# Two linear sides of 1024 x 5120 with small layers behind: one pass of the last layers, 12 blocks of the first tile loaded elsewhere, the first side's last tile in two loads

### What does this kernel compute?

```python
# wfts, bfts: (1024, 5120) f32; stm: (1024, 1); ft_w: (4, 5120); l1_w: (8, 8); l2_w: (1, 8)
w = einsum('bf,of->bo', wfts, ft_w) + ft_b
b = einsum('bf,of->bo', bfts, ft_w) + ft_b
acc = stm * concatenate([w, b], axis=1) + (1.0 - stm) * concatenate([b, w], axis=1)
l1_x = clip(acc, 0.0, 1.0)
l2_x = clip(einsum('bi,oi->bo', l1_x, l1_w) + l1_b, 0.0, 1.0)
return einsum('bi,oi->bo', l2_x, l2_w) + l2_b
```

### Which lines change?

Tile 0 of the first side is loaded without its last 12 blocks. These come after tile 2's load, for rows 0 to 63 in 8 loads of eight rows to their own place, and after tile 3's load, for rows 64 to 127 in 16 loads of four rows to a buffer of their own on partitions 0 to 63; partitions 64 to 127 of the old place are zeroed, and the moved rows have matmuls of their own. The first side's last tile comes in two loads. The last layers are done once, for all tiles, at the end. PE's matmuls ahead of time on the second side (24 blocks of six tiles) become 48 matmuls whose result isn't used; 32 blocks of the second side's first half are kept for the time in which the second half's pieces arrive, and for 30 blocks of the second half all eight tiles are multiplied together.

```diff
+LOW_STEP, OWN, OTHER = 4, 8, 4
+LOW_BLOCKS = 12
+LOW_FIRST = BLOCKS - LOW_BLOCKS
+HALF_P = P // 2
+SIDE_P = OTHER * LOW_STEP
+LOW_QUARTERS = HALF_P // Q
...
-SPREAD = ((0, 20), (20, 20), (40, 20), (60, 10), (70, 10))
-STEPS = (*((FIRST_PIECES - 1 + i, first, blocks, 0, HALF_T) for i, (first, blocks) in enumerate(SPREAD)),
+KEPT = ((1, 48, 8), (3, 56, 8), (4, 64, 8), (5, 72, 8))
+SPREAD = ((30, 15), (45, 15), (60, 10), (70, 10))
+STEPS = (*((FIRST_PIECES + i, first, blocks, 0, HALF_T) for i, (first, blocks) in enumerate(SPREAD)),
+         (FIRST_PIECES + HALF_T, *RANGES[0], 0, TILES),
          *((FIRST_PIECES + (i + 1) * HALF_T, first, blocks, HALF_T, HALF_T)
-           for i, (first, blocks) in enumerate(RANGES)))
+           for i, (first, blocks) in enumerate(RANGES) if i > 0))
...
-AHEAD_B, AHEAD_T = 24, 6
+WARM, WARM_T = 24, 5
...
-GN = Q
+GN = 2 * Q
...
+        moved = sb("moved", [HALF_P, 2, LOW_BLOCKS * Q])
...
         @block.sync
             for half in range(2):
+                part = slice(half * HALF_F, HALF_F if half == 0 else LOW_FIRST * Q)
+                sp.dma_start(rows[0][:, 0, part], feats[0][:, 0, part]).then_inc(first_loaded[half], 16)
+            for t in range(1, TILES - 1):
+                sp.dma_start(rows[t // HALF_T][:, t % HALF_T], feats[0][:, t]).then_inc(row_loaded[t - 1], 16)
+                if t == 2:
+                    for q in range(LOW_QUARTERS):
+                        for r in range(LOW_STEP):
+                            p = q * Q + r
+                            own = slice(p, p + (OWN - 1) * LOW_STEP + 1, LOW_STEP)
+                            sp.dma_start(rows[0][own, 0, low_part], feats[0][own, 0, low_part]).then_inc(low_loaded, 16)
+                if t == 3:
+                    sp.wait_ge(moved_zeroed, 1)
+                    for a in range(2):
+                        for q in range(LOW_QUARTERS):
+                            for r in range(LOW_STEP):
+                                p = q * Q + r
+                                there = slice(p, p + (OTHER - 1) * LOW_STEP + 1, LOW_STEP)
+                                p += HALF_P + a * SIDE_P
+                                upper = slice(p, p + (OTHER - 1) * LOW_STEP + 1, LOW_STEP)
+                                sp.dma_start(moved[there, a], feats[0][upper, 0, low_part]).then_inc(moved_loaded, 16)
+            for half in range(2):
                 part = slice(half * HALF_F, (half + 1) * HALF_F)
-                sp.dma_start(rows[0][:, 0, part], feats[0][:, 0, part]).then_inc(first_loaded[half], 16)
-            for t in range(1, TILES):
-                sp.dma_start(rows[t // HALF_T][:, t % HALF_T], feats[0][:, t]).then_inc(row_loaded[t - 1], 16)
+                sp.dma_start(rows[1][:, HALF_T - 1, part], feats[0][:, TILES - 1, part]).then_inc(last_loaded[half], 16)
...
         @block.vector
+                if t == 2:
+                    dve.wait_ge(low_loaded, 16 * LOW_QUARTERS * LOW_STEP)
+                    part = rows[0][0:HALF_P, 0, low_part]
+                    nc.vector.transpose(part, part).then_inc(low_turned, 1)
+                if t == 3:
+                    dve.wait_ge(moved_loaded, 32 * LOW_QUARTERS * LOW_STEP)
+                    part = moved[:].rearrange("p a f -> p (a f)")
+                    nc.vector.transpose(part, part).then_inc(moved_turned, 1)
...
         @block.tensor
-            pe.wait_ge(tiles_turned, AHEAD_T)
-            multiply(0, 0, AHEAD_B, 0, AHEAD_T)
+            pe.wait_ge(tiles_turned, WARM_T)
+            with pe.Fori(0, WARM):
+                for j in range(2):
+                    nc.tensor.matmul(p_y[j * Q:(j + 1) * Q, 0:WARM_T * Q],
+                                     w_diag[:, j].rearrange("p q s o -> p (q s o)"),
+                                     raw[0][:, 0:WARM_T, j * Q:(j + 1) * Q], start=True, stop=True)
             pe.wait_ge(tiles_turned, TILES)
-            multiply(0, AHEAD_B, HALF_B // 2 - AHEAD_B)
-            multiply(0, 0, AHEAD_B, AHEAD_T, TILES - AHEAD_T)
+            multiply(0, 0, HALF_B // 2)
             pe.wait_ge(tiles_turned, TILES + 1)
-            multiply(0, HALF_B // 2, HALF_B // 2).then_inc(unit_done, 1)
...
+            multiply(0, HALF_B // 2, KEPT[0][1] - HALF_B // 2)
+            for pieces, first, blocks in KEPT:
+                pe.wait_ge(tail_turned, pieces)
+                multiply(0, first, blocks)
...
             for i, (pieces, *part) in enumerate(STEPS):
-                if i == X1_FIRST:
...
                 pe.wait_ge(tail_turned, pieces)
-                last = multiply(1, *part, last=i in (FIRST_DONE, len(STEPS) - 1), after=i > FIRST_DONE)
...
+                last = multiply(1, *part, last=i == len(STEPS) - 1)
             last.then_inc(b_summed, 1)
             pe.wait_ge(b_mixed, 1)
-            add_groups(1, 1, stop=True).then_inc(x1_sum, 1)
+            add_groups(1).then_inc(x1_sum, 1)
```

More of the change, by code:

```diff
@@ L34 @@
 FIRST_PIECES = 2 * HALF_T - 1
-SPREAD = ((0, 20), (20, 20), (40, 20), (60, 10), (70, 10))
-STEPS = (*((FIRST_PIECES - 1 + i, first, blocks, 0, HALF_T) for i, (first, blocks) in enumerate(SPREAD)),
+KEPT = ((1, 48, 8), (3, 56, 8), (4, 64, 8), (5, 72, 8))
+SPREAD = ((30, 15), (45, 15), (60, 10), (70, 10))
+STEPS = (*((FIRST_PIECES + i, first, blocks, 0, HALF_T) for i, (first, blocks) in enumerate(SPREAD)),
+         (FIRST_PIECES + HALF_T, *RANGES[0], 0, TILES),
          *((FIRST_PIECES + (i + 1) * HALF_T, first, blocks, HALF_T, HALF_T)
-           for i, (first, blocks) in enumerate(RANGES)))
-FIRST_DONE = len(SPREAD) - 1
-X1_FIRST, X2_FIRST, Y_FIRST = range(FIRST_DONE + 2, FIRST_DONE + 5)
-AHEAD_B, AHEAD_T = 24, 6
+           for i, (first, blocks) in enumerate(RANGES) if i > 0))
+WARM, WARM_T = 24, 5
 W_SPLIT = 8
@@ L119, in evaluate @@
         w_sums = sb("w_sums", [P, N])
[L120 to L126, removed]
+        moved = sb("moved", [HALF_P, 2, LOW_BLOCKS * Q])
+        x1 = sb("x1", [P, GN])
+        x2 = sb("x2", [P, GN])
+        y_out = sb("y_out", [PAIRS, GN])
         acc = [ps(f"acc{s}", [P, 512]) for s in range(SIDES)]
@@ L131, in evaluate @@
         p_l1w = ps("p_l1w", [P, 512])
-        p_x1 = [p_stm, ps("p_x1", [P, 512])]
-        p_x2 = [p_l1w, ps("p_x2", [P, 512])]
-        p_y = [p_cols, ps("p_y", [P, 512])]
+        p_x1 = ps("p_x1", [P, 512])
+        p_x2 = ps("p_x2", [P, 512])
+        p_y = ps("p_y", [P, 512])
         first_loaded = [sem(f"first_loaded{half}") for half in range(2)]
-        row_loaded = [sem(f"row_loaded{t}") for t in range(1, TILES)]
+        row_loaded = [sem(f"row_loaded{t}") for t in range(1, TILES - 1)]
+        last_loaded = [sem(f"last_loaded{half}") for half in range(2)]
         loaded = [sem(f"loaded{t}") for t in range(TILES)]
         tail_loaded = [sem(f"tail_loaded{k}") for k in range(len(PIECES))]
+        low_loaded = sem("low_loaded")
+        moved_loaded = sem("moved_loaded")
+        upper_zeroed = sem("upper_zeroed")
+        moved_zeroed = sem("moved_zeroed")
+        low_turned = sem("low_turned")
+        moved_turned = sem("moved_turned")
         small_in_place = sem("small_in_place")
@@ L162, in evaluate @@
         w_mixed = sem("w_mixed")
-        first_summed = sem("first_summed")
-        first_copied = sem("first_copied")
-        first_mixed = sem("first_mixed")
         b_summed = sem("b_summed")
         b_mixed = sem("b_mixed")
[L168 to L177, removed]
         x1_sum = sem("x1_sum")
@@ L184, in evaluate @@
         stored = sem("stored")
-        halves = out.rearrange("(h b r) o -> h b (r o)", h=2, r=Q)
+        by_pair = out.rearrange("(h b r) o -> b h (r o)", h=2, r=Q)
+        low_part = slice(LOW_FIRST * Q, BLOCKS * Q)
         rows = [x[:].rearrange("p (t h) f -> p t (h f)", h=2) for x in raw]
@@ L216, in _ @@
             sp.wait_ge(y_ready, 1)
-            sp.dma_start(halves[1], y_out[1][:]).then_inc(stored, 16)
-            sp.wait_ge(first_stored, 16)
+            sp.dma_start(by_pair, y_out[:].rearrange("b (h r) -> b h r", h=2)).then_inc(stored, 16)
             sp.wait_ge(stored, 16)
@@ L225, in _ @@
             nc.gpsimd.memset(part_row[:], 1.0 / NQ).then_inc(row_set, 1)
+            nc.gpsimd.memset(moved[:], 0.0).then_inc(moved_zeroed, 1)
+            pool.wait_ge(moved_zeroed, 1)
             nc.gpsimd.memset(w_diag[:], 0.0).then_inc(diag_zeroed, 1)
             pool.wait_ge(diag_zeroed, 1)
+            nc.gpsimd.memset(rows[0][HALF_P:P, 0, low_part], 0.0).then_inc(upper_zeroed, 1)
+            pool.wait_ge(upper_zeroed, 1)
             pool.wait_ge(small_in_place, SMALL_IN)
@@ L236, in _ @@
             nc.gpsimd.tensor_tensor(mixed[0][:], w_sums[:], mix[0][:], ALU.mult).then_inc(w_mixed, 1)
[L237 to L247, removed]
         @block.scalar
@@ L272, in _ @@
             nc.scalar.copy(w_sums[:], acc[0][:, 0:N]).then_inc(w_copied, 1)
[L273 to L282, removed]
         @block.vector
@@ L309, in _ @@
                         dve.wait_ge(first_loaded[half], 16)
```

(86 more changed lines are left out.)

### Where does the old version spend its time?

One profiled execution on the slowest core, in us unless ns is written; L12 is line 12 of the kernel. 1 busy time (PEld: TensorE's weight loads), 2 busy tenths in 40 slices (PEclk: granted clock), 3 DMA queues, 4 the chain that ended last, 5 costly groups with the idle time before them and its releaser, 6 DMA issues.

```text
span 109.7 us, 2657 instructions
## 1 busy us (share of the span) xinstructions
PE 52.9 (48%) x1236; PEld 44.6 (41%) x1236; DVE 91.7 (84%) x61; ACT 14.8 (13%) x20; POOL 8.1 (7%) x14
## 2 busy tenths in 40 slices
PE   0003920000039959000029995723989706998771
PEld 0004810000039958000029994702556305988550
DVE  0003599999999957989899999999999999999941
ACT  0404999900000000000000000010000000001000
POOL 8903000000000000000000000020000000001120
PEclk9999999999999999995555599679599985589999
DMA  3999999999999999999999999999999999999500
GB/s 71 388 432 466 418 426 455 418 440 448 388 455 426 431 440 396 446 418 411 422 422 418 417 429 420 426 417 429 412 412 411 412 406 405 397 396 387 166 4 1
DMA packets 6474, 42.20 MB, mean 385 GB/s; under 512 B 800, under 2 KB 2336, under 8 KB 4160
## 3 DMA queue, kind: packets, MB, share of 16 engines
q1 hardware_dynamic: 6368, 41.95, 92.4%
q10 hardware_dynamic: 96, 0.10, 0.3%
HBM read 42.04 MB, written 0.00 MB: 383 GB/s over the span
## 4 chain that ended last, share of the span: by engine, by line
DMA 53%; PE 25%; DVE 12%; SPq 4%; issue 3%; ACT 0%
DMA raw<-wfts 44%; PE acc L367 12%; PE acc L377 11%; DVE raw L304 9%; DMA raw<-bfts 9%; SPq L207 3%; DVE raw L313 3%; SPq L205 1%; PE p_x L403 0%; PE p_l1w L359 0%; PE p_x L410 0%; DVE mixed L327 0%; ACT b_sums L274 0%; PE p_y L417 0%; DVE y_out L335 0%
## 5 line engine op out<-in xcount | busy, mean ns | idle before, releaser
L313 DVE STREAM_TRANSPOSE raw<-raw 128x2560 f32<-128x2560 f32 x16 | 44.1, 2812 | 2.9 <-DMA raw<-wfts 2.9
L304 DVE STREAM_TRANSPOSE raw<-raw 128x2560 f32<-128x2560 f32 (+6 forms) x36 | 45.2, 1326 | 0.2 <-DMA raw<-bfts 0.2
L367 PE MATMUL acc<-raw,w_diag 128*32 128x128 f32 x640 | 23.9, 322 | 33.8 <-DVE raw L313 30.7
L367 PEld LDWEIGHTS acc<-raw,w_diag 128*32 128x32 f32 x640 | 22.4, 132 | 35.0 <-issue 21.2
L377 PE MATMUL acc<-raw,w_diag 128*32 128x128 f32 (+3 forms) x528 | 23.3, 339 | 10.0 <-DVE raw L304 8.9
L377 PEld LDWEIGHTS acc<-raw,w_diag 128*32 128x32 f32 x528 | 17.2, 127 | 15.8 <-DVE raw L304 10.5
L263 ACT COPY w_diag<-w_cols 32x640 f32<-32x640 f32 x8 | 10.4, 1349 | 0.2 <-DVE w_cols L288 0.2
L287 DVE COPY to_all<-small 32x128 f32<-32x128 f32 x1 | 0.2, 215 | 9.5 <-DMA small<-params 9.5
L272 ACT COPY w_sums<-acc 128x256 f32<-128x256 f32 x1 | 0.4, 372 | 49.9 <-PE acc L367 49.9
L342 PE MATMUL p_cols<-small,to_all 32*128 32x38 f32 x2 | 0.6, 402 | 9.9 <-DVE to_all L287 9.9
L236 POOL TENSOR_TENSOR mixed<-w_sums,mix 128x256 f32<-128x256 f32 x1 | 0.7, 724 | 62.0 <-ACT w_sums L272 62.0
(11 more groups left out here) (45 smaller groups left out, 14.4 us busy)
## 6 DMA issues: line engine op xcount, KB each, us to landing
raw<-wfts SPq DMA_DIRECT2D x7, 2560.0 KB, 30.7
raw<-bfts SPq DMA_DIRECT2D x9, 1280.0 KB, 21.1
raw<-bfts SPq DMA_DIRECT2D x6, 640.0 KB, 13.2
raw<-wfts SPq DMA_DIRECT2D x2, 1280.0 KB, 7.3
raw<-bfts SPq DMA_DIRECT2D x4, 480.0 KB, 16.7
raw<-bfts SPq DMA_DIRECT2D x4, 320.0 KB, 15.0
raw<-bfts SPq DMA_DIRECT2D x4, 240.0 KB, 12.2
raw<-bfts SPq DMA_DIRECT2D x4, 160.0 KB, 9.2
```

The source lines that it names most:

```text
L304: return nc.vector.transpose(part, part)
L313: nc.vector.transpose(part, part).then_inc(rows_turned, 1)
L367: done = nc.tensor.matmul(acc[0][j * Q:(j + 1) * Q, group * HALF_T * Q:(group + 1) * HALF_T * Q], w_diag[:, b].rearrange("p q s o -> p (q ...
```

### How long did it take before?

| what | value |
|---|---|
| time, median of 3 runs | 111.21 us (111.07 to 111.29) |
| the profiled execution's own time | 111.53 us |
| its span in the trace | 109.7 us |
| VectorE (DVE) busy | 91.7 us, 84% of the span, 61 instructions |
| TensorE (PE) busy | 52.9 us, 48%, 1236 instructions |
| memory traffic | 42.20 MB in 6474 packets, 800 of them under 512 B; mean 385 GB/s |
| queue of ScalarE (4 loads of 8 rows, 1 store of 16 rows) | 96 packets |
| 20 to 40 us | 428 GB/s, DVE busy 19.98 us |
| wait of VectorE for the first side's loads (L313) | 2.9 us in three waits, the longest 1.8 (before tile 5) |
| wait of VectorE for the second side's loads (L304) | 0.2 us in one wait, at 81.5 us |
| granted clock of PE, 90 to 95 us; 95 to 100 us; after | 0.50; 0.82; 1.00 |

### What was predicted before the run?

VectorE was taken as the bound, waiting for loads in the first side's last tiles and almost without gaps from 54.0 us. With 0.3 us off its end and 0.15 net behind it, 0.45 us off gave 110.75 us, range 110.1 to 111.5.

### Did it help?

Run time went up by 1.3%.

The changed kernel takes 112.69 us (112.44 to 112.74, five runs) against 111.21 us; the ratio is 1.0129, with a 95% interval of 1.0112 to 1.0147. It is slower, by about 1.45 us.

What follows compares the result with a forecast made beforehand.

Steps and rivals of the forecast that it cites:

- moving rows relieves eight transfer engines and so takes 0.3 us off the end of VectorE: First side's tile 0: eight engines lose 64 x 1,536 bytes, 0.46 us less some 0.07; VectorE ends 0.3 us earlier.
- the price of a small load: On the four engines that take 16 extra rows each: 0.9 us for bytes and as much for packets.
- strongest way to slower: Four engines' extra rows outweigh their lead at 48 us; tiles 5 and 6 land later, VectorE ends 0.4 us later: 111.5 us.
- who was late in the kernel before: End of transfers: half the engines busy until 103.5 to 104 us; the relief helps if the eight are the late ones.
- a load of n rows (four, eight) runs on n engines: Small loads: the 800 packets under 512 B fit eight rows on eight engines and four rows on four.
- the last tile in two loads: First side's last tile: its 0.5 us wait goes, VectorE meets the transfers again at 81.5 us; alone only 0.2 us gained.
- the end: After VectorE's last transposes: PE's last step saves 0.55 us, wider last layers cost about 0.13 and 0.27; net 0.15 saved.
- the granted clock: On PE: the warm-up and the kept blocks should hold the clock near 1.0, so PE does not fall behind.

### Why was the prediction wrong?

The prediction was 110.75 us, faster; the kernel takes 112.69 us, slower. The main cause is the moved rows: without them the changed kernel takes 111.50 us, and added alone to the kernel before they bring it from 111.21 to 112.31 us (0.8% slower, interval 0.5% to 1.1%). Their 24 small loads made four of the 16 transfer engines 2.6 us late, and every later load waited for these four.

**The step that failed: moving rows relieves eight transfer engines and so takes 0.3 us off the end of VectorE.** The trace records when each of the 16 transfer engines finishes its part of a load, by an increment of the load's semaphore. By these increments the relief is there, about as large as the bytes gave it (0.46 us): eight engines finished tile 4 of the first side at 33.25 us on the mean, where before the mean of all was 33.84 and that of the earliest eight 33.68. But a tile is ready when its last engine is (tile 4's last increment came at 36.50 us, and VectorE started on it at 36.53), and the small loads made others the last. A load of four rows runs on four engines, one row each, and all 16 such loads went to the same four, since just four increments are that late; these finished tile 4 at 36.4 us, where the latest of all had been at 34.1 in the kernel before. In every later load four increments close together come last. Tiles 5 and 6 landed 0.8 us later, the piece that gates the end of VectorE at 82.7 us instead of 81.7, and VectorE ended at 105.77 instead of 104.93 us: 0.84 us later, where 0.3 us earlier had been forecast.

**Mis-sized: the price of a small load.** The prediction named this as its strongest way to slower, with 0.9 us for bytes and as much for packets, and 111.5 us in all. The four engines ended tile 4 about 2.0 us behind the four that had only the loads of eight rows: 16 rows, 0.12 us each. In the trace a row of 1,536 bytes takes 65 ns and the semaphore's increment 9, so 50 ns of each are in no packet; what they are, no run shows. With four blocks moved in place of twelve, 512 bytes a row, the packet takes 27 ns, and yet the four were 1.84 us behind and the kernel took 112.90 us: on an engine that gets one row of a load of four, the load costs about 0.12 us with either size. The eight loads of eight rows, which moved no bytes to another engine, made the four that had only these 0.6 us late against the mean of before (34.44 against 33.84); against the eight spared engines (33.25) it is 1.2 us, 0.15 us a row. In all, the four with both kinds were 2.6 us late at tile 4 where the prediction's way to slower had 1.8, and VectorE ended 0.84 us later where it had 0.4.

**Misread: who was late in the kernel before.** In the windows half of the engines end at 102 us and half at 103.5 to 104. The prediction's relief was to help if the eight engines that lost rows were the late half. The increments show that there was no such half when the rows were moved. Until tile 4 all 16 engines were within 0.73 us. Then one after another fell 1.1 to 1.6 us back. There are nine packets of instructions of 16,384 bytes, on a queue of their own (0.15 MB and 0.5% of 16 engines' span on the page; 1.0 to 1.1 us each in the trace), and with each of the first eight the number of late engines rises by one, in a load then landing or in the next:

```
instruction packets begin at 38.3 45.5 60.6 66.8 73.3 83.7 89.9 100.3 103.9
before, tile 4       33.41 33.48 33.70 33.73 33.75 33.77 33.78 33.83 33.90 33.92 33.93 33.96 33.98 34.02 34.13 34.14
before, tile 5       39.50 39.58 39.81 39.83 39.85 39.86 39.88 39.92 40.00 40.01 40.02 40.06 40.08 40.12 40.22 41.79
before, tile 6       45.60 45.67 45.91 45.95 45.96 45.97 46.02 46.10 46.11 46.12 46.15 46.17 46.22 46.32 47.61 47.89
before, last piece  101.90 102.24 102.26 102.26 102.41 102.43 102.45 102.61 103.52 103.72 103.79 103.98 103.98 103.99 104.04 104.35
```

One engine is late at tile 5, two at tile 6, eight at the last piece, as many as such packets had ended by then. So the kernel before had no half that was slow throughout. When tiles 5 and 6 landed, one and two engines were late, by some 1.6 us: that was all the room that the engines which took the rows had, and they became 2.6 us late. The Trainium skill, "Runtime: NRT & Kernel Launch", section "Instruction fetch mechanics", states that an engine's program is fetched in blocks of 16 KiB by a DMA queue of its own; the size of these nine packets agrees. It calls the cost of crossing such a block "mostly hidden"; here the steps of 1.1 to 1.6 us above are not hidden from a kernel that waits for the latest transfer engine.

**Right: a load of n rows (four, eight) runs on n engines.** The packets under 512 B rose by 128. By increments: 64 for eight loads on eight engines, 64 for sixteen on four, 16 for the additional load of the last tile, less 16 for the store saved. The Trainium skill, "DMA: Bandwidth & Descriptors", section "Why a DMA increments its semaphore by 16 and not by 1", says that a DMA issued as these are, by SyncE, takes the largest number of engines, at most 16, that divides the slowest dimension of both its sides, and of the engines the lowest-numbered ones. The trace agrees with the number; which engines they are it doesn't record.

**Right in mechanism: the last tile in two loads.** The wait of 0.53 us went and came back at the second side's loads, as forecast. The 0.2 us that were to remain did not show: added alone it gave 111.31 us, a ratio of 1.0002 (0.9984 to 1.0019).

**Too hopeful: the end.** The single pass was to save 0.55 us on PE's last step and to cost 0.40 in wider layers. The cost was right: from the product to the store 2.43 us against 2.04. The saving was 0.25: VectorE waited 0.72 us for PE after its last transposes where it had waited 0.97, because the last step's ten instructions alone take 0.64 us from release to end, not the 0.36 that ten take in a run (30 took 1.07). And the kernels that kept the two passes, with the moved rows alone or the last tile split alone, also waited only 0.72 us in their profiles, so that this saving can't be put down to the single pass. The net is 0.13 us lost after VectorE's last transposes in the trace, and the kernel without moved rows is 0.24% (0.09% to 0.39%) slower than the kernel before.

**Right, and without a gain that shows: the granted clock.** From 90 to 95 us it was 1.00, the higher of its two levels, after the matmuls for warming and the kept blocks, where it had been 0.50, the lower one. With the last tile split alone it was 0.50 there too, and VectorE waited for PE at the end for the same 0.72 us.

In the span VectorE's later end (0.84) and the end behind it (0.13) make up the difference of 0.9 to 1.0 us between the two profiled executions. Their own times differ by 1.21 us; the 0.2 to 0.3 us outside the span stay open. Open too is why the moved rows alone made VectorE end only 0.55 us later (105.48 us), and whether fewer loads an engine would have helped, for example the same rows by loads of eight on eight engines: no run has them.

### What carries over to other kernels?

Count the loads that each transfer engine gets, not only its bytes: a load of few rows puts its whole overhead on few engines, here 0.12 us a row, and 16 of them put four engines two microseconds further back for the rest of the kernel. Before moving bytes away from "slow" engines, look at when they fell behind: here it was one instruction packet each, at times spread over the kernel, and no fixed half. And a wait that is taken away ahead of a stage paced by transfers comes back in that stage.

### What did the runs show of the hardware?

- A row by itself on an engine costs about 0.12 us in loads of four rows, with 512 bytes as with 1,536 (packets of 27 and 65 ns, plus 9 ns for the increment), and 0.15 us in loads of eight.
- An engine does not catch up: the four late engines were 3.2 us behind the earliest eight at tile 4 (36.42 against 33.25), and at the last piece four are still about 3 us behind the earliest three (104.9 against 101.6 to 102.1).
- A packet of 16 KB of instructions takes 1.0 to 1.1 us, and with each one more engine is 1.1 to 1.6 us late from then on; eight of them had split 16 engines that were within 0.73 us into two halves when the last piece of the kernel before landed.
